# Fewer semaphore waits within an engine, and the identity expert moved from GpSimd to VectorE

### What is the reference?

```python
# attention: time mixing, three projections, the WKV recurrence, output projection
xx = concatenate([zeros_like(x[:, :1]), x[:, :-1]], axis=1)
xk = x * time_mix_k + xx * (1 - time_mix_k)        # likewise xv, xr
k, v, r = xk @ W_key.T, xv @ W_value.T, xr @ W_receptance.T
y = _wkv(-exp(time_decay), time_first, k, v)       # scan over tokens
attn = (sigmoid(r) * y) @ W_output.T
# feed-forward: top 2 of 16 experts by softmax, normalized into combine[:, e]
routed = combine[:, 15:16] * flat                  # the identity expert
for e in range(15):
    z = silu(flat @ expert_gate_w[e]) * (flat @ expert_up_w[e]) @ expert_down_w[e]
    routed = routed + combine[:, e:e + 1] * z
gate = causal_conv(hidden_states, conv_w)          # 3 taps
shared = (silu(gate) * (hidden_states @ shared_up_w)) @ shared_down_w
# the layer
x = x + attn(layernorm(x))
x = x + shared + routed                            # both of layernorm(x)
```

### What was edited?

The helper gets a second kind of call, `indep=True`: such an instruction waits only for what stood before the run of independent calls it belongs to, not for its neighbour in the run. A wait for a value that was already waited for is left out. The eight-fold loops of the attention (mixing, scans, accumulation, evictions, one of the exponentials) and the routed experts' accumulation are marked so. The identity expert's eight operations go from GpSimd to VectorE, ahead of its shared-expert work; GpSimd starts the loads of `comb15` and `comb0` together, and that of `comb1`, which uses the buffer of `comb15`, after the identity expert.

```diff
+        self.run_base = 0
+        self.last_w = 0
-    def do(self, f, key=None):
-        if self.self_sync and self.v > 0:
-            self.eng.wait_ge(self.sem, self.v)
+    def do(self, f, key=None, indep=False):
+        target = self.run_base if indep else self.v
+        if self.self_sync and target > 0 and target > self.last_w:
+            self.eng.wait_ge(self.sem, target)
+            self.last_w = target
         inst = f()
         inst.then_inc(self.sem, 1)
         self.v += 1
+        if not indep:
+            self.run_base = self.v
...
                             VS.do(lambda cc=cc: v.tensor_tensor_scan(
                                 P_ch[:, cc, 1:], ewb[:, cc, :], w1[:, cc, :],
-                                P_ch[:, cc, 0:1], OP.mult, OP.add))
+                                P_ch[:, cc, 0:1], OP.mult, OP.add), indep=True)
...
                     for od in range(CC):
-                        SS.do(lambda od=od: s.copy(v_sb[:, od, :], pb[od][:]))
+                        SS.do(lambda od=od: s.copy(v_sb[:, od, :], pb[od][:]), indep=True)
...
-                gp_seq = ["comb0", "comb1"]
+                gp_seq = ["comb15", "comb0", "comb1"]
...
                 @blk4.gpsimd
                 def _(g):
-                    GS.eng = g
-                    g.dma_start(fl(cb[1][:]),
-                                comb_d[15][None, :].broadcast_to([128, T])).then_inc(s_cb[1], 16)
-                    g.wait_ge(s_cb[1], 16)
-                    for tc in range(4):
-                        cbc = cb[1][:, tc, :].unsqueeze(1).broadcast_to([128, CC, 512])
-                        hf = fl(h[:]).bitcast(F32).rearrange("p (cc t) -> p cc t", t=512)
-                        GS.do(lambda tc=tc, cbc=cbc, hf=hf: g.tensor_tensor(
-                            hf[:], ln2x[:, :, 2 + tc * 512: 2 + (tc + 1) * 512], cbc, OP.mult))
-                        dst = acc[:, :, tc * 512:(tc + 1) * 512] if "id" in parts else hf[:]
-                        GS.do(lambda tc=tc, dst=dst, hf=hf: g.tensor_tensor(
-                            dst, acc[:, :, tc * 512:(tc + 1) * 512], hf[:], OP.add), f"id{tc}")
...
                             if nm == "comb1":
-                                pass
+                                g.wait_ge(s_dv, MS("v:id3"))
...
                 @blk4.vector
                 def _(v):
                     VS.eng = v
-                    v.wait_ge(s_gp, MS("g:id3"))
+                    v.wait_ge(s_cb[1], 16)
+                    for tc in range(4):
+                        cbc = cb[1][:, tc, :].unsqueeze(1).broadcast_to([128, CC, 512])
+                        hf = fl(h[:]).bitcast(F32).rearrange("p (cc t) -> p cc t", t=512)
+                        VS.do(lambda tc=tc, cbc=cbc, hf=hf: v.tensor_tensor(
+                            hf[:], ln2x[:, :, 2 + tc * 512: 2 + (tc + 1) * 512], cbc, OP.mult))
+                        dst = acc[:, :, tc * 512:(tc + 1) * 512] if "id" in parts else hf[:]
+                        VS.do(lambda tc=tc, dst=dst, hf=hf: v.tensor_tensor(
+                            dst, acc[:, :, tc * 512:(tc + 1) * 512], hf[:], OP.add), f"id{tc}")
...
                                 VS.do(lambda dst=dst, ac=ac, oc=oc, tc=tc: v.tensor_tensor(
-                                    dst, ac, pc4[(oc % 2) * 4 + tc][:], OP.add))
+                                    dst, ac, pc4[(oc % 2) * 4 + tc][:], OP.add), indep=True)
```

### What did one profiled run look like?

The page is one execution under the profiler, slowest core; times in us unless marked ns, Lnnn a source line. Parts: engine busy times, 40 slices in busy tenths (PEclk is TensorE's granted clock), DMA queues, the critical chain, the costliest instruction groups (busy, mean ns, idle before and its releaser), DMA issues.

```text
span 2823.8 us, 21641 instructions; the slowest of 8 cores (2807.5 to 2823.8 us)
## 1 busy us (share of the span) xinstructions
PE 1871.2 (66%) x7648; PEld 784.9 (28%) x7648; DVE 1199.2 (42%) x1700; ACT 365.3 (13%) x615; POOL 132.4 (5%) x96
## 2 busy tenths in 40 slices
PE   3524326134043478887887888878878888788787
PEld 1211112011011233333333333333333333333333
DVE  4384583652665021242443443433424424434244
ACT  0421421323200000101001001000010010010100
POOL 0000000000010710000000000000000000000000
PEclk8656668567575789898998989989989989889898
DMA  6704406114071000032131121321321212213202
GB/s 150 119 0 60 60 0 89 30 21 69 0 106 29 10 15 1 0 53 38 15 53 23 30 38 16 53 37 16 53 38 15 41 22 43 38 16 53 30 1 119
DMA packets 69306, 112.77 MB, mean 40 GB/s; under 512 B 2592, under 2 KB 37424, under 8 KB 68160
## 3 DMA queue, kind: packets, MB, share of 16 engines
q0 software_dynamic: 63856, 94.50, 22.9%
q1 hardware_dynamic: 5344, 16.91, 1.7%
HBM read 197.28 MB, written 8.52 MB: 73 GB/s over the span
## 4 chain that ended last, share of the span: by engine, by line
PE 53%; DVE 9%; POOL 2%; issue 2%; ACT 1%; DVEq 0%; DMA 0%; ACTq 0%; POOLq 0%
PE pc L716 18%; PE pc L742 16%; PE pc L730 15%; DVE h L777 4%; DVE sg L776 4%; PE pc L681 2%; POOL acc L650 1%; PE pc L700 1%; POOL h L647 1%; ACT sg L806 1%; PE pc L689 1%; DVE acc L785 1%; DVE h L759 0%; DVEq L36 0%; DMA cb<-comb_dram 0%
## 5 line engine op out<-in xcount | busy, mean ns | idle before, releaser
L716 PE MATMUL pc<-ln2x,wsl 128*128 128x512 bf16 x1920 | 516.1, 435 | 191.6 <-ACT sg L806 190.3
L742 PE MATMUL pc<-h,wsl 128*128 128x512 bf16 x1920 | 457.1, 401 | 100.4 <-DVE h L777 99.6
L776 DVE TENSOR_TENSOR sg<-sg,pc 128x512 f32<-128x512 f32 x240 | 165.0, 688 | 819.0 <-PE pc L730 800.0
L730 PE MATMUL pc<-ln2x,wsl 128*128 128x512 bf16 x1920 | 427.6, 379 | 0.0
L785 DVE TENSOR_TENSOR acc<-acc,pc 128x512 f32<-128x512 f32 x480 | 330.1, 688 | 178.7 <-PE pc L742 139.2
L716 PEld LDWEIGHTS pc<-ln2x,wsl 128*128 128x128 bf16 x1920 | 205.6, 109 | 501.0 <-issue 337.7
L806 ACT ACTIVATE sg<-pc 128x512 f32<-128x512 f32 x240 | 143.6, 598 | 1514.8 <-PE pc L716 1008.5
L742 PEld LDWEIGHTS pc<-h,wsl 128*128 128x128 bf16 x1920 | 189.1, 102 | 368.5 <-issue 186.0
L371 PE MATMUL pb<-mx,wsla 128*128 128x512 bf16 x512 | 133.7, 430 | 179.1 <-DVE mx L225 156.5
L730 PEld LDWEIGHTS pc<-ln2x,wsl 128*128 128x128 bf16 x1920 | 187.6, 98 | 230.2
L371 PE MATMUL pb<-sry,wsla 128*128 128x512 bf16 x256 | 66.6, 429 | 187.3 <-DVE sry L277 95.1
(11 more groups left out here) (122 smaller groups left out, 945.0 us busy)
## 6 DMA issues: line engine op xcount, KB each, us to landing
wsl<-gw POOLq DMA_DIRECT2D x15, 1024.0 KB, 10.2
wsl<-uw POOLq DMA_DIRECT2D x15, 1024.0 KB, 10.2
wsl<-dw POOLq DMA_DIRECT2D x15, 1024.0 KB, 11.0
acc<-x SPq DMA_DIRECT2D x4, 2048.0 KB, 24.0
wsla<-wk POOLq DMA_DIRECT2D x4, 2048.0 KB, 17.6
wsla<-wv POOLq DMA_DIRECT2D x4, 2048.0 KB, 18.2
wsla<-wr POOLq DMA_DIRECT2D x4, 2048.0 KB, 28.6
wsla<-wo POOLq DMA_DIRECT2D x4, 2048.0 KB, 17.7
```

Of the source, the lines that this page charges most:

```text
L716: inst = t.matmul(pc4[tc][:], slot_ap(3 * e)[:, kc, ocI * 128:(ocI + 1) * 128], ln2x[:, kc, 2 + tc * 512: 2 + (tc + 1) * 512], start=(kc = ...
L730: inst = t.matmul(pc4[4 + tc][:], slot_ap(3 * e + 1)[:, kc, ocI * 128:(ocI + 1) * 128], ln2x[:, kc, 2 + tc * 512: 2 + (tc + 1) * 512], sta ...
L742: inst = t.matmul(pc4[(oc % 2) * 4 + tc][:], slot_ap(3 * e + 2)[:, kcI, oc * 128:(oc + 1) * 128], h[:, kcI, tc * 512:(tc + 1) * 512], star ...
L776: VS.do(lambda sl=sl, tc=tc: v.tensor_tensor(sl[:], sl[:], pc4[4 + tc][:], OP.mult))
```

### How fast was the old version?

| | before |
|---|---|
| time, median of 2 runs (range) | 2824.59 us (2823.58 to 2825.59) |
| the profiled execution's own time | 2825.73 us |
| span of its slowest core | 2823.8 us |
| TensorE matmuls busy | 1871.2 us (66%) |
| VectorE busy | 1199.2 us (42%) |
| ScalarE busy | 365.3 us (13%) |
| GpSimd busy | 132.4 us (5%) |
| 225 to 415 us (attention): TensorE, VectorE, ScalarE busy, granted clock | 72.2, 106.3, 51.5 us, 0.67 |
| 928 to 1000 us (identity expert): TensorE, VectorE, GpSimd busy, granted clock | 29.2, 0.6, 65.9 us, 0.71 |
| 1126 to 2824 us (routed experts): TensorE, VectorE busy, granted clock | 1398.2, 666.7 us, 0.90 |

### Did it help?

Change in run time: -3.7%.

| | before | after |
|---|---|---|
| time, median (lowest) | 2825.64 us (2820.54), 10 runs | 2719.97 us (2718.78), 11 runs |
| ratio, with its 95% interval | | 0.963 (0.9599 to 0.966) |
| the profiled execution's own time | 2825.73 us | 2719.03 us |
| span of its slowest core | 2823.8 us | 2717.5 us |
| TensorE matmuls busy | 1871.2 us | 1861.0 us (68%) |

In some executions the cores of a die ran at a lower granted clock and took up to some ten per cent longer; mildly disturbed ones remain in the ratios of the experiments and widen their intervals, so the times given there are those of undisturbed executions (before, beside them: 2820.7 to 2829.4 us).

The account below looks back on a forecast made before the run. The prediction took the hand-over to the shared expert and the attention stage to bound the change. Its terms, 30 + 26 + 15 + 6 = 77 us off 2824.6 us, gave 2748 us, within 2715 to 2780 us.

Parts of the forecast that it names:

- the hand-over: Before the shared expert: VectorE's gating product waits for eight GpSimd operations; moving them to VectorE brings it forward by 30 us.
- the attention: Attention stage, about 190 us per 512 tokens, a chain around VectorE's loop; terms of 26, 15 and 6 us off.
- the routed experts' additions: In the routed experts: order kept, additions mostly hidden behind matmuls, so given nothing.
- The identity expert: Its eight 128x4096 operations on VectorE: 4.45 us each, with gaps 36 us, ending near 969 us; 30 us gained.
- The scans: VectorE's loop in the attention: at most 60 gaps of 107 ns vanish per 512 tokens, 26 us for the four.
- neighbours that overlap: In the attention: 6 us more allowed if operations without waits also overlap, an estimate no row bears out.
- The other attention operations: Mixing products, accumulation and ScalarE's evictions and exponentials on the attention's path: some 15 us off.
- The counter-risk: Routed experts: denser TensorE work granted 0.82 clock instead of 0.90, about 135 us more, 2880 us; slower by over 2%: 0.03.

### Why was the prediction right, and where its sum was off?

The time fell, as forecast, and lay inside the stated range of 2715 to 2780 us, but at its lower end: 2720 us where 2748 us was the likeliest. The direction rested on two steps that held, the hand-over and the attention. The 28 us between the two are mostly in the attention, whose terms came to 47 us where 72.4 us were measured; the rest is the routed experts' additions, which were given nothing, while that stage became 5.9 us shorter.

**The main cause.** Two thirds of the gain is the attention: its last output projection starts 72.4 us earlier (767.5 to 695.1 us, mean over the cores). It comes from leaving out the waits inside runs of independent operations. With those of the attention alone left out, the kernel took 2761.9 to 2764.0 us (before: 2820.7 to 2829.4 us) and that projection came 69.8 us earlier; with those of the scans alone, 2789.1 to 2793.4 us and 42.2 us earlier. Each such wait made an operation stand until its predecessor had wholly ended. That cost about twice the idle gap that the trace shows between the two.

**The identity expert: right.** The forecast was 4.45 us for each operation on VectorE, by the slope between 512 and 1024 columns, and 30 us less in all. The operations take 4.425 us, and the hand-over, from the first convolution to the shared expert's first down-projection, fell from 74.6 to 45.0 us, by 29.6 us; with this move alone it fell by 29.5 us and the kernel took 2797.1 to 2802.2 us.

**The scans: mis-sized.** The attention runs in four blocks of 512 tokens, each with four rounds of 16 scans. (The prediction writes 32 scans per 128 tokens; there are 16, and its 60 gaps per block are counted from 16.) The prediction took these 60 gaps of 107 ns, 26 us for the four blocks, and allowed 6 us, on no row, for neighbours that overlap; with the waits between scans alone left out, the attention came 42.2 us earlier. Two errors met. The overlap is nearly as large as the gap: 16 scans take 6.22 us where they took 9.42 us, 200 ns less per scan, of which 107 ns is gap. And not all rounds count: in every block the first round ends long before VectorE's next operation may start, which waits for ScalarE's 24 sigmoid operations (18.96 us of idle before, 22.48 us after, in the second block). That leaves 12 rounds of 3.2 us, 38 us; the other 4 us are no more than two traces of the same attention code differ by. That the direct neighbour is what matters is shown by the scans that wait for the one before last: 2786.8 to 2789.8 us, no slower than without waits.

The Trainium skill, on the page "VectorE: DVE Perf Modes", section "The DRAIN you can't avoid", says that leaving out semaphores between VectorE operations saves nothing, 13.88 us either way for eight copies. For the operations here the trace disagrees: 3.11 us of records for eight scans without waits, where it was 4.60 us with them. The measurement decides. The same section of the Trainium skill also says that a next operation that is not held starts earlier, and with this the trace agrees.

**The other attention operations: mis-sized in the same way.** The mixing products, the accumulation and ScalarE's evictions and exponentials were put at 15 us; with all waits inside runs of the attention left out it came 69.8 us earlier, 27.6 us more than with those of the scans alone. Eight mixing products take 5.39 instead of 6.74 us, eight evictions 4.02 instead of 5.30 us, eight exponentials 2.46 instead of 3.88 us, so each run saves about twice its seven gaps of some 0.1 us. Two sets of mixing products, two of evictions and one of exponentials lie on the path of a block; by these rows that is an estimated 6.7 us a block and 27 us for the four. One step of the path was wrong but cost little: VectorE's accumulation after the output projection was counted, yet the value projection then still waits for its weights by DMA (18.68 us in the second block), so a faster accumulation changes nothing there.

**The routed experts' additions: a wrong zero.** They were given nothing because they hide behind matmuls. They do hide: TensorE waited 1.2 us for them in 1681 us. Still, in the changed kernel with those additions waiting again that stage took 1684.1 instead of 1675.0 us (the kernel 2730.2 to 2733.5 us), and in the kernel before with only their waits left out 1665.4 instead of 1680.9 us (the kernel 2803.4 to 2812.5 us). The gain is in TensorE's speed: in the latter it is busy for 1374.4 instead of 1389.6 us with the same matmuls. After its waits it is back at full clock sooner in more of the experts: of two experts in a row after the same wait of 6.64 us for VectorE, one shows a granted clock of 0.50 and 0.58 in its first two stretches of 3.2 us and takes 112.4 us, the other 0.58 and 1.00 and 109.4 us. With the additions alone 7 of the 14 experts timed so are of the short kind, before 2 or 3.

**The counter-risk did not come true, but part of the gain is given back.** The prediction's strongest way to a slower kernel was a granted clock of 0.82 in the routed experts, where TensorE, less idle ahead of them, would lose some 135 us. Over that stage the granted clock was 0.90 before and 0.89 after. With the identity expert or the attention alone the stage did take longer, 1685.5 and 1688.1 us against 1680.9 us, with one or none of the short experts, so 5 to 7 us of those gains were given back; that the shorter idle time ahead of the stage caused this is not shown. In the whole change the additions outweigh it, and the stage takes 1675.0 us.

**What stays open.** Why a given expert falls into the short or the long case was not settled. The additions move the stage in both directions, put in or left out, but with waits on them it took 1681 to 1688 us, without them 1665 or 1675 us, differing with what else was changed. Why shorter additions, which TensorE hardly waits for, change this is not shown.

### What carries over to other kernels?

Do not let an operation wait for its direct neighbour on the same engine where it does not use that neighbour's result: for short operations (128 to 512 columns) that cost about twice the visible gap, on VectorE and on ScalarE alike. Longer operations were not tried. For the scans a wait for the operation before last was free, so a helper that must keep some order may try that. Read the price of a repeated operation as busy plus idle over the count and never from the mean duration, and count only the rounds that no other engine's work covers.

### What did the runs show of the hardware?

Records of neighbouring operations overlap once no wait stands between them: 128 scans of 462 ns each in 49.8 us of busy time, 480 additions of 683 ns in 297.7 us, so 620 ns each for 512 columns. With a wait for the scan before last they overlap as much, 128 scans of 461 ns in 49.9 us. The page "Vector Engine (DVE) Microarchitecture Reference" of the Trainium skill, section "Measured stream behaviour on trn2", gives 1.0417 ns per column and about 75 ns per instruction once instructions overlap, measured on integer streams; by that an addition would take an estimated 608 ns, and the trace's 620 ns agrees within 2%.

The granted clock after a wait of TensorE is not the same each time: after 6.64 us of waiting the next two stretches of 3.2 us ran at 0.50 and 0.58 of full speed in one expert, at 0.58 and 1.00 in the next one of the same kernel. An expert of the second kind is 3.0 us shorter. With 7 and with none of 14 experts of that kind the stage of 15 experts took 1665.4 and 1688.1 us with the same matmuls in it: 21 of these 23 us by that count.
